# Stacked attention rows put four partitions apart, and stacked keys laid out pair by pair

### Which function is being tuned?

```python
x = x + attention(layernorm(x), ctx, ctx)        # q, k, v: 128x128 projections with biases
def attention(...):
    scores = einsum('bhqd,bhkd->bhqk', q, k) / sqrt(8)
    return (softmax(scores) @ v) @ Wo.T + bo
x = x + gated_ffn(layernorm(x))                  # two score branches, top_k(32), x @ weight, scatter
```

### What does the change do?

The 96 rows of a stack are no longer adjacent by run (24, 16 and 8 partitions of half 0, then of half 1). They are dealt out with a step of four partitions: half 0 takes the partitions that are 0 and 1 modulo 4, half 1 those that are 2 and 3. The run of three parts covers partitions 0 to 92 (+2a), the run of two 1 to 61 (+2a), the run of one 65 to 93 (+2a). All rows of queries and keys move together, so the contraction is the same.

In a row of the key stack a head's 512 columns were ordered half, key, pair (a pair's keys four elements apart, read with a stride by TensorE); now they are ordered pair, half, key, so that a pair's 128 columns are adjacent. The activation that takes the keys out of PSUM orders its output to suit. A row of one half is then no longer 16 pieces of 512 bytes but 64 pieces of 128 bytes.

```diff
+STRIDE = 4
+def spread(a, n):
+    start = {3: 0, 2: 1, 1: 1 + STRIDE * 2 * DH}[n] + 2 * a
+    return slice(start, start + STRIDE * (n * DH - 1) + 1, STRIDE)
...
-        kst = [sb(f"kst{s}", [128, HEADS, 2, SEQ * PAIRS], BF16) for s in range(STACKS)]
+        kst = [sb(f"kst{s}", [128, HEADS, PAIRS, 2, SEQ], BF16) for s in range(STACKS)]
...
                 for a in range(2):
-                    r = a * ROWS
                     for n in RUNS:
                         first = PARTS - n if to_keys else 0
-                        src = scratch[s][a, first:first + n].rearrange("n (i h) t -> (n i) h t", h=HEADS)
-                        dst = kst[d][r:r + n * DH, :, a, :] if to_keys else qst[d][r:r + n * DH, :, :]
+                        src = scratch[s][a, first:first + n].rearrange("n (i h) t -> (n i) (h t)", h=HEADS)
+                        rows = spread(a, n)
+                        dst = (kst[d][rows, :, :, a, :].rearrange("r h p m -> r (h p) m") if to_keys
+                               else qst[d][rows, :, :].rearrange("r h t -> r (h t)"))
+                        if to_keys:
+                            src = src.rearrange("r (x m) -> r x m", m=SEQ)
                         sp.dma_start(dst, src).then_inc(moved[d], 16)
-                        r += n * DH
...
             def k_cols(s, rows, h, p):
-                return kst[s][0:rows, h, :, :].rearrange("r a (m p) -> r (a m) p", p=PAIRS)[:, :, p]
+                return kst[s][0:rows, h, p, :, :].rearrange("r a m -> r (a m)")
...
-                act.activation(k32[:, :].rearrange("c (m p) -> c p m", p=PAIRS),
-                               ps_proj[:, :].rearrange("c (p m) -> c p m", p=PAIRS), ACT.Identity,
+                act.activation(k32[:, :].rearrange("c (a p m) -> c p a m", a=2, p=PAIRS),
+                               ps_proj[:, :].rearrange("c (p a m) -> c p a m", a=2, p=PAIRS), ACT.Identity,
                                bias=bqk_sb[:, 1:2]).then_inc(act_k, 1)
```

More of the change, by code:

```diff
@@ L118, in build @@
         for s in range(2):
-            room = kst[s][:, :, :, :].bitcast(F32).rearrange("p h a t -> p (h a t)")
+            room = kst[s][:, :, :, :, :].bitcast(F32).rearrange("r h p a m -> r (h p a m)")
             picked.append(room[:, 0:1024].rearrange("p (t c) -> p t c", t=PAIRS))
@@ L236, in _ @@
                     load_x(2)
-                sp.dma_start(kst[s][MROWS:KROWS, :, :, :].rearrange("r h a t -> r (h a t)"), minus_rows).then_inc(rows_in, 16)
+                sp.dma_start(kst[s][MROWS:KROWS, :, :, :, :].rearrange("r h p a m -> r (h p a m)"), minus_rows).then_inc(rows_in, 16)
             def write_parts(g, parts, scratch, done, moved, ready):
@@ L757, in _ @@
             dve.memset(nothing[:, :], 0.0).then_inc(dve_half, 1)
-            dve.memset(kst[0][:, :, :, :].bitcast(F32).rearrange("p h a t -> p (h a t)"), 0.0).then_inc(dve_zero, 1)
+            dve.memset(kst[0][:, :, :, :, :].bitcast(F32).rearrange("r h p a m -> r (h p a m)"), 0.0).then_inc(dve_zero, 1)
             for t in range(FIRST, LAST + 2):
@@ L780, in _ @@
                 if t == FIRST + 1:
-                    dve.memset(kst[2][:, :, :, :].bitcast(F32).rearrange("p h a t -> p (h a t)"), 0.0).then_inc(dve_zero, 1)
+                    dve.memset(kst[2][:, :, :, :, :].bitcast(F32).rearrange("r h p a m -> r (h p a m)"), 0.0).then_inc(dve_zero, 1)
                     for s in range(2):
@@ L879, in split_keys @@
                 pool.tensor_tensor(k_parts[:, 0, :], k_rest[:, :], k_parts[:, 1, :], ALU.subtract).then_inc(gp_split, 1)
-            pool.memset(kst[1][:, :, :, :].bitcast(F32).rearrange("p h a t -> p (h a t)"), 0.0).then_inc(gp_zero, 1)
+            pool.memset(kst[1][:, :, :, :, :].bitcast(F32).rearrange("r h p a m -> r (h p a m)"), 0.0).then_inc(gp_zero, 1)
             pool.wait_ge(dve_half, 1)
@@ L958, in layouts @@
         lin[2 * GATES, n * DIM:(n + 1) * DIM] = p[f"ffn_{side}_lin_b"]
-    minus = np.zeros((KROWS - MROWS, HEADS, 2, HALF), mybir.dt.np(BF16))
+    minus = np.zeros((KROWS - MROWS, HEADS, PAIRS, 2, SEQ), mybir.dt.np(BF16))
     for a in range(2):
-        minus[2 * a:2 * a + 2, :, a] = -1.0
+        minus[2 * a:2 * a + 2, :, :, a] = -1.0
     return {
```

### Where does the old version spend its time?

The page is one execution under the profiler, slowest core; times in us unless marked ns, Lnnn a source line. Parts: engine busy times, 40 slices in busy tenths (PEclk is TensorE's granted clock), DMA queues, the critical chain, the costliest instruction groups (busy, mean ns, idle before and its releaser), DMA issues.

```text
span 641.9 us, 15602 instructions
## 1 busy us (share of the span) xinstructions
PE 466.5 (73%) x5186; PEld 354.5 (55%) x5186; DVE 465.3 (72%) x2221; ACT 388.6 (61%) x1060; POOL 281.7 (44%) x346
## 2 busy tenths in 40 slices
PE   3346998999989999897998845676655666666531
PEld 1114775767767767676777723465544554455431
DVE  7424466676567667775566425999999999999991
ACT  3313475667656676665655639767677677666762
POOL 6331354235533355432311111366555666666665
PEclk9995698999889899998879975556555555555555
DMA  5877867698767987777761000000000000000000
GB/s 147 129 154 151 151 113 151 143 166 144 132 132 167 161 135 141 153 139 141 113 113 32 4 0 2 1 17 17 35 17 17 17 17 17 17 18 17 17 18 33
DMA packets 64953, 52.80 MB, mean 82 GB/s; under 512 B 6810, under 2 KB 57179, under 8 KB 63323
## 3 DMA queue, kind: packets, MB, share of 16 engines
q1 hardware_dynamic: 62696, 51.27, 41.3%
q10 hardware_dynamic: 2176, 0.52, 0.4%
HBM read 34.47 MB, written 16.78 MB: 80 GB/s over the span
## 4 chain that ended last, share of the span: by engine, by line
DVE 39%; PE 27%; DMA 15%; SPq 7%; issue 6%; ACT 4%; POOL 2%; POOLq 0%; ACTq 0%; DVEq 0%
DVE kst L839 19%; DVE top_next L830 11%; DMA qst<-q_scratch 9%; SPq L258 7%; PE ps_pv L315 6%; PE ps_row L350 5%; DVE top_first L830 4%; PE ps_col L300 3%; DMA qst<-mT 3%; PE ps_mix L336 2%; PE ps_proj L370 2%; PE ps_proj L376 2%; DMA cT<-in_ctxT_dram 2%; PE ps_proj L383 2%; DVE m L715 1%
## 5 line engine op out<-in xcount | busy, mean ns | idle before, releaser
L715 DVE TENSOR_REDUCE m<-ps_row 128x8 f32<-128x512 f32 x128 | 86.8, 688 | 66.2 <-PE ps_row L350 65.9
L839 DVE MATCH_REPLACE8 kst<-top_next,kst 128x128 f32<-128x128 f32 x384 | 108.6, 437 | 0.0
L350 PE MATMUL ps_row<-kst,qst 96*64 96x128 bf16 x1024 | 89.0, 292 | 23.8 <-DMA qst<-q_scratch 16.8
L852 POOL TENSOR_SCALAR ve<-ag 128x4 f32<-128x4 f32 x32 | 7.4, 230 | 194.5 <-DVE ag L707 193.3
L523 ACT ACTIVATE pT<-ps_col 128x512 f32<-128x512 f32 x128 | 69.8, 599 | 30.7 <-PE ps_col L300 30.3
L830 DVE MAX8 top_next<-kst 128x8 f32<-128x128 f32 x384 | 85.6, 435 | 0.0
L839 DVE MATCH_VALUE_LOAD kst<-top_next,kst 128x8 f32 x384 | 83.2, 242 | 0.0
L350 PEld LDWEIGHTS ps_row<-kst,qst 96*64 96x64 bf16 x1024 | 53.5, 123 | 51.9 <-issue 35.0
L315 PEld LDWEIGHTS ps_pv<-vx,pT 128*64 128x64 f32 x2048 | 67.4, 142 | 16.5 <-issue 10.6
L315 PE MATMUL ps_pv<-vx,pT 128*64 128x18 f32 x2048 | 73.4, 215 | 0.8 <-ACT pT L523 0.8
L497 PE MATMUL ps_proj<-wf_sb,x2T 128*128 128x128 f32 x128 | 33.2, 441 | 46.6 <-ACT x2T L659 46.6
(11 more groups left out here) (99 smaller groups left out, 1113.6 us busy)
## 6 DMA issues: line engine op xcount, KB each, us to landing
k_scratch<-k_parts SPq DMA_DIRECT2D x32, 192.0 KB, 9.6
q_scratch<-q_parts SPq DMA_DIRECT2D x32, 192.0 KB, 5.8
kst<-k_scratch SPq DMA_DIRECT2D x32, 192.0 KB
qst<-q_scratch SPq DMA_DIRECT2D x32, 192.0 KB
xr<-in_x_dram SPq DMA_DIRECT2D x16, 256.0 KB, 9.6
cT<-in_ctxT_dram SPq DMA_DIRECT2D x16, 256.0 KB, 9.9
kst<-k_scratch SPq DMA_DIRECT2D x32, 128.0 KB
qst<-q_scratch SPq DMA_DIRECT2D x32, 128.0 KB
```

The costliest lines, as they stand in the source:

```text
L350: mm = pe.matmul(ps_row[b % 2][pp * SEQ:(pp + 1) * SEQ, hh, :, :], qst[s][0:MROWS, h, p * SEQ:(p + 1) * SEQ], k_cols(s, MROWS, h, p), star ...
L715: dve.tensor_reduce(m32[:, b // 4, :, 4 * j:4 * j + 4].rearrange("q a h -> q h a"), ps_row[b % 2][:, :, :, :], AX.X, ALU.max).then_inc(dve ...
L839: ins = dve.match_replace(picked[s][:, p, cols], top[:, n, :], src, PICKED)
```

### What were the times without the change?

| what | before |
|---|---|
| median of three runs | 644.69 us |
| the profiled execution, its span | 643.67 us, 641.9 us |
| busy: PE, DVE, ACT, POOL | 466.5, 465.3, 388.6, 281.7 us |
| attention stage, 200 to 250 us: PE, DVE, ACT busy | 47.02, 34.31, 31.94 of 50 us |
| attention stage, 200 to 250 us: granted clock, DMA share, GB/s | 0.97, 0.77, 146 |
| issues of the key stacks on the sync queue | at 205.29, 225.16 and 245.07 us |
| packets of the whole kernel | 64953, 52.80 MB |
| keys out of PSUM (L535), one ACTIVATE of 128x512 | 1231 ns |

### Did it help?

New time over old: 0.9518, so faster.

The changed kernel took 615.99 us (median of four runs, 613.6 to 624.72) against 646.9 us before in the same series: a ratio of 0.9518, 95% interval 0.9444 to 0.9593. The forecast was 628 us, in the range 606 to 680; the direction was right, the gain was 31 us where 17 were forecast. The execution profiled after was the longest of the four (624.72 us, span 622.9 us), so its lines understate the gain.

What follows compares the result with a forecast made beforehand. The prediction took the attention period to be bound by a loop through the stack transfers, nearly balanced with TensorE; about 1 us a period, some 16 us, gave a time near 628 us, range 606 to 680.

Steps and rivals of the forecast that it cites:

- The loop through the transfers: Attention stage: maxima, issues until 251.66, landing 10.10 us later, then TensorE; said to close the 19.9 us period, nearly balanced with TensorE.
- The size of the gain from the loop: Attention periods: about 1 us each, some 16 us in all; at most TensorE's idle 1.75 us a period, 28 us over 16 groups.
- The price of the pieces: Key transfers: 4,608 more packets a group at 19 ns, 5.5 us on each of 16 engines, less than the spread's expected gain.
- that rival: Stack transfers: spread brings nothing, pieces cost 5.5 us a group, loop passes on 3.5; about 700 us; slower by over 1%: 0.25.
- should gain little: TensorE's own reads of the key stack in attention: little gain expected from the change, no size given.
- that factor of two: Stack transfers: about 180 GB/s at full share against about 360 for second-stage stores; spreading the rows should gain much of it.

### Why was the forecast right in direction, and where its sizes were off?

**The main cause is where the stacked rows lie; the key layout adds nothing that these runs can measure.** The stacks are the query and key rows that the sync queue reads back from DRAM for each group of sequences. With these rows four partitions apart alone, keys and TensorE's reads as before, the kernel took 616.7 us (ratio 0.9549, 0.9483 to 0.9616), the whole change 616.0 (0.9518, 0.9444 to 0.9593). With the key layout alone it took 683.1 us (1.0551). The same bytes in the same packets took 41.3% of the DMA engines' time with rows adjacent and 29.2% with rows four apart; a query packet of 8 KB lasted 746 ns on the mean and then 463.

**The loop through the transfers: right, with TensorE close behind.** The forecast said that the period, from one group to the next, closes through issues and landing of the stacks, nearly balanced with TensorE, which was busy for 18.15 of 19.9 us. With only TensorE's reads shortened (median of a row matmul, one of those for the row maxima, 294 to 219 ns) the kernel took 651.6 us, ratio 1.0055 (0.9967 to 1.0143), and the row matmuls waited 21.1 us for query stacks instead of 16.8. A busy share of 91% did not make TensorE worth shortening. The balance was near all the same: the chain that ended last, before the change, holds the landing of query stacks in six of the 16 groups and elsewhere mostly runs through TensorE, and with the rows apart TensorE was busy for 17.75 of 18.88 us.

**The size of the gain from the loop: off by nearly half, and this is the step that failed.** The forecast read one undisturbed period in the middle, took about 1 us from it and multiplied by 16. With the rows apart alone, the stretch from the first to the last of the stack issues fell from 304.8 to 279.0 us. Its twelve later periods gave the 1.0 us each of the forecast (20.2 to 19.2 us on the mean), but the first three gave 13.9 us: they took 62.2 us together before and 48.3 then. The sign stood in the trace: of the 16.8 us that row matmuls waited for query stacks before, 11.3 fall in two waits within the first 60 us, and with the rows apart 2.3 are left. Between 50 and 60 us TensorE was busy for 3.85 us of 10 before (granted clock 0.50, the lower of its levels) and for 9.48 with the rows apart (0.83). The whole change shortened the same stretch as much, to 279.1 us, but divided otherwise: 1.5 us from each later period, where the shorter matmuls count too, and 7.1 us from the first three. The line of the kernel before, 50 to 60 us (busy time of PE first; the last three are granted clock, DMA share and GB/s):

```profile
50.00:60.00 10.00, 3.85 (x48) 2.75 (x45) 5.06 (x9) 3.35 (x7) 1.16 (x1) 0.50 0.90 176
```

**The price of the pieces: right in kind, too high.** The forecast put 19 ns on a packet of 128 bytes, 5.5 us a group on each engine, and 700 us if the spread brought nothing. A packet of 128 bytes takes 13.0 ns on the mean when the rows are apart and 20.6 when they are adjacent. The key layout alone, with adjacent rows, cost 35 us, 2.2 us a group, which is that rival, at 683 us; the queue took 2.6 us a group more of each engine (45.4% of 675.3 us against 41.3% of 641.9). In the chain that ended last the price shows as longer issuing on the sync queue, 10.4 us a group instead of 7.2, a lengthening that the forecast did not count; the landing behind it was no longer. With the rows apart there was room: the twelve later periods are as long with small pieces (18.7 and 18.6 us in two runs) as with large ones and the same short matmuls (18.6).

**TensorE's reads: "should gain little" was wrong for the matmuls and right for the time.** A batch of eight row matmuls takes 0.34 us of the chain after against 0.56 before at the same place, 0.22 us, eight times a period. Rows apart plus neighbouring reads took 615.1 us, the rows alone 616.7, with intervals that overlap. Once the transfers are out of the way the chain runs through short steps of VectorE and ScalarE between the matmuls, so shorter matmuls mostly become idle time: TensorE was busy for 46.8 of 50 us with the rows alone and for 43.8 with the shorter reads too. What the twelve later periods did save, about 0.6 us each, a third period at the lower level of the clock gave back by more than half (4.2 of 7.2 us); whether the matmuls would show in the time without it, no run tells.

**Why adjacent rows are slow.** The forecast took the few neighbouring partitions for the cause, by comparing 180 GB/s at full share with the 360 of stores that cover all partitions, and expected much of that factor of two. The runs bear out that it is where the rows lie: with the rows four apart alone, one period moved 158 GB/s at a share of 0.57, by the same working 277, a factor of 1.5. How far apart rows must lie the forecast did not say. Two partitions apart gave 618.4 us against 620.5 for the whole change on the same chip, with 8 KB packets of 487 ns. The Trainium skill, page "SBUF — State Buffer", section "Door 1: The DMA port swizzle", says that four neighbouring partitions, and those 32 further on, share one of 16 DMA ports. By its map, an estimate, 24 adjacent rows reach 6 ports, 24 rows two apart 8, and 24 rows four apart 16. The packets agree with it in that adjacent rows are the slow ones (746 ns, 487 and 463 two and four apart), but show nothing of the step from 8 ports to 16: two executions of the whole change differ as much (451 and 480 ns). No trace here shows a port, so the mechanism inside the memory stays open.

### What carries over to other kernels?

When a transfer writes fewer rows than there are partitions, deal the rows out over the partitions before anything else: it cost nothing on the path here and was the whole gain, and a step of two was already enough. Read the start of a pipeline separately from its steady periods, since a faster transfer pays most where nothing is there yet to overlap it. Before shortening an engine that is busy for 90% of a period, look at what ends the period; and when two edits come together, run each alone, for one can carry the cost of the other.

### What did the runs show of the hardware that was not expected?

- Issuing a transfer to rows with a step takes the sync queue longer: six query transfers took 2.39 us with adjacent rows and 3.97 with rows four apart (3.93 with the rows alone). Cutting the keys into pieces of 128 bytes lengthened six key issues from 4.47 to 5.94 us, and to 6.98 with adjacent rows. With the rows apart issuing was 3% of the chain that ended last; with adjacent rows and small pieces it was 19%, before the change 7%.
- A bf16 matmul of 128 columns whose moving operand lies four elements apart has a median of 294 ns and costs about 0.06 us within a batch of eight (0.47 us of the chain); with neighbouring columns 219 ns and 0.03 us (0.24 us). Loading 128 strided columns as weights differs less: 118 ns, and 98 with neighbours.
- Crowding spreads: with the stacks' rows adjacent, even 2 KB packets of other tiles took 128 ns instead of 102, and the writing out of the key parts landed after 9.6 us instead of 3.7.
